# Graph-attention stage with masks, tables and flat sums placed anew, and row statistics taken whole in the tail

### Which function is being tuned?

```
h = relu(layernorm(x))
for each head:
    Wx    = h @ Ws[head] + Wb[head]
    s     = leaky_relu(Wx[v_tgt] @ a_w[:64] + Wx[v_src] @ a_w[64:] + a_b)   # slope 0.2
    alpha = segment_softmax(s, v_tgt)
    out   = segment_sum(alpha * Wx[v_src], v_tgt)
x = x + all heads side by side
h = relu(layernorm(x))          # rows of 512, input of the fourth layer
```

### What does the change do?

- Masks of even heads go to AH and those of odd heads to HT. Six masks of head 0 instead of three are made among the first tables, and they no longer wait for the end of the projection.
- The weighted features get three buffers instead of two, and run two tiles ahead. The denominators of the second table move out of the start of the stage to the second round of tables.
- The transposes of the extremes and their spreading to all partitions stand inside the projection of tile 5, at its products 4 and 10, instead of behind tiles 5 and 6.
- Flat sums of tiles 0 to 7 stand before head 0, those of 8 and 9 between heads 0 and 1; ACT stores the last two after the masks of head 2.
- DVE cuts the masks of head 2 ahead of the first `add_head`; head 0 is added before the masks of head 3.
- Row statistics are taken in the tail alone, over 512 elements, where before 384 were measured early and 128 in the tail. The tail has three groups (3, 3 and 4 tiles) instead of four (3, 3, 3 and 1).

```diff
-FLAT_SLOT = [0, 1, 2, 3, 0, 2, 1, 0, 2, 3]
+FLAT_SLOT = [0, 1, 2, 3, 0, 1, 2, 3, 2, 3]
+BEFORE_HEADS = 8
-EARLY = (4, 6, 8)
-MASKS_AT = [1, 1, 1, 1, 2, 2, 2, 2, 2, 3]
+EARLY = (1, 2, 3, 4, 5, 7)
+MASKS_AT = [1, 1, 1, 1, 1, 1, 2, 2, 2, 2]
-POST_AFTER = [9, 8, 6, 5, 3, 2]
-SPLIT = 6 * DH
+POST_AFTER = [None, 7, 6, 5, 3, 2]
+LAST_GROUPS = [[(0, 1, 3)], [(1, 1, 3)], [(2, 1, 3), (3, 1, 1)]]
...
-            home, i = (HTb, k) if h % 2 == 0 and k < 8 else (RWb, k - 8) if h % 2 == 0 else (AHb, k) if k < 9 else (RWb, 2)
+            home, i = (HTb, k) if h % 2 == 1 and k < 8 else (RWb, k - 8) if h % 2 == 1 else (AHb, k) if k < 9 else (RWb, 2)
...
                     if i in EARLY:
-                        act.wait_ge(s_wx, T)
                         excess(0, j)
                         j += 1
+                act.wait_ge(s_wx, T)
                 act.wait_ge(s_one, 1)
...
-                    if i > 0:
+                    if 0 < i <= BEFORE_HEADS:
                         store_flat(i - 1)
-                store_flat(T - 1)
                 for h in range(2, HEADS):
                     for k in range(T):
                         excess(h, k)
                     if h + 2 < HEADS:
                         load_rows(h + 2)
+                    if h == 2:
+                        for t in range(BEFORE_HEADS, T):
+                            store_flat(t)
...
-                store_projection(6)
-                store_projection(7)
+                store_projection(5)
                 dve.wait_ge(s_fac, 1)
-                for s in range(2):
...
+                denominators(1, link)
...
             def flat_tables():
 
-                store_projection(8)
-                dve.wait_ge(s_wxv, 9)
+                store_projection(6)
+                dve.wait_ge(s_wxv, 7)
                 weighted(0)
+                weighted(1)
                 for i in range(T):
-                    if i == 1:
-                        store_projection(9)
-                        dve.wait_ge(s_wxv, T)
-                    if i + 1 < T:
-                        weighted(i + 1)
+                    if i < 3:
+                        store_projection(7 + i)
+                    if i + 2 < T:
+                        dve.wait_ge(s_wxv, min(8 + i, T))
+                        weighted(i + 2)
                     dve.wait_ge(s_pr, i + 1)
                     table_low(i)
...
+                denominators(0, fl)
                 weighted(T)
+                weighted(T + 1)
...
-                while done < 2 * T:
+                while done < 3 * T:
                     masked_counts(done)
                     done += 1
                 dve.wait_ge(s_be, T)
                 dve.wait_ge(s_tab, 2 * T)
-                for h in range(HEADS - 2):
+                add_head(0, ALL_BANKS, fl)
+                for h in range(1, HEADS - 2):
                     for k in range(T):
                         masked_counts(T * (h + 2) + k)
                         if k == POST_AFTER[h]:
                             add_head(h, ALL_BANKS, fl)
-                        if h + 3 == HEADS and k > 3:
-                            early_statistics(k - 4)
                 add_head(HEADS - 2, ALL_BANKS, fl)
-                for m in range(6, T):
-                    early_statistics(m)
-                normalise_sums(lambda group: add_head(HEADS - 1, [group], fl))
+                normalise_sums(lambda groups: add_head(HEADS - 1, groups, fl))
...
-                for g, group in enumerate(BY_BANK):
+                for g, groups in enumerate(LAST_GROUPS):
...
-                        ins = nc.vector.bn_stats(stats[0:P, m, 1, :], X[0:P, m, SPLIT:D])
+                        ins = nc.vector.bn_stats(stats[0:P, m, :], X[0:P, m, :])
...
-                    layer_products(ps[:, PROJECTED[m % 3], :], m, (WG,)).then_inc(s_wx, 1)
+                    layer_products(ps[:, PROJECTED[m % 3], :], m, (WG,),
+                                   among={4: turn_extremes, 10: spread_extremes} if m == 5 else None).then_inc(s_wx, 1)
...
-                for t in range(FIRST, T):
+
+                def flat_tile(t):
+
                     if FLAT_STORED[t] > 0:
                         pe.wait_ge(s_be, FLAT_STORED[t])
                     for k in range(T):
                         ins = flat(t, k)
                     ins.then_inc(s_bt, 1)
 
+                for t in range(FIRST, BEFORE_HEADS):
+                    flat_tile(t)
+
                 for h in range(HEADS - 1):
                     if h < 2:
-                        pe.wait_ge(s_be, (8, T)[h])
+                        pe.wait_ge(s_be, (BEFORE_HEADS - 2, T)[h])
...
+                    if h == 0:
+                        for t in range(BEFORE_HEADS, T):
+                            flat_tile(t)
```

More of the change, by code:

```diff
@@ L55 @@
 ALL_BANKS = [(0, 3, 3), (3, 1, 1)]
-BY_BANK = [(0, 1, 3), (1, 1, 3), (2, 1, 3), (3, 1, 1)]
 FIRST = 3
-FLAT_SLOT = [0, 1, 2, 3, 0, 2, 1, 0, 2, 3]
+FLAT_SLOT = [0, 1, 2, 3, 0, 1, 2, 3, 2, 3]
+BEFORE_HEADS = 8
 FLAT_STORED = [max([j + 1 for j in range(t) if FLAT_SLOT[j] == FLAT_SLOT[t]], default=0) for t in range(T)]
-EARLY = (4, 6, 8)
-MASKS_AT = [1, 1, 1, 1, 2, 2, 2, 2, 2, 3]
+EARLY = (1, 2, 3, 4, 5, 7)
+MASKS_AT = [1, 1, 1, 1, 1, 1, 2, 2, 2, 2]
 MASKS_BY = [len(EARLY) + sum(MASKS_AT[:i]) for i in range(T + 1)]
-POST_AFTER = [9, 8, 6, 5, 3, 2]
-SPLIT = 6 * DH
+POST_AFTER = [None, 7, 6, 5, 3, 2]
+LAST_GROUPS = [[(0, 1, 3)], [(1, 1, 3)], [(2, 1, 3), (3, 1, 1)]]
 LN_SCALE, UNIT_SCALE = 1024.0, 32768.0
@@ L166, in gnn_kernel @@
         stat = sb("stat", [128, 2, 6], F32)
-        stats = sb("stats", [128, T, 2, 6], F32)
+        stats = sb("stats", [128, T, 6], F32)
         moments = sb("moments", [128, T, 4], F32)
@@ L239, in gnn_kernel @@
         td_big = HN[:, 7860:7940].rearrange("p (h t) -> p h t", h=HEADS)
-        td_rows = HN[:, 7940:7940 + P]
-        PR = HN[:, 8070:8070 + 2 * D].rearrange("p (u h n) -> p u h n", u=2, h=HEADS)
+        td_rows = HN[:, 7560:7560 + P]
+        PR = HN[:, 8064:8064 + 3 * D].rearrange("p (u h n) -> p u h n", u=3, h=HEADS)
         SH = HN[:, 7700:7700 + T * 65].rearrange("p (t n) -> p t n", t=T)
@@ L285, in sums_of, with tiles_of @@
             return ps[0:P, at:at + nq, 0:130 * nr].rearrange("p q (r s n) -> p q r s n", r=nr, s=2)
+        def tiles_of(groups):
+            return 3 * groups[0][0], 3 * groups[-1][0] + groups[-1][1] * groups[-1][2]
         def base_of(t):
@@ L628, in table_high @@
                 act.wait_ge(s_pr, i + 1)
-                nc.scalar.copy(table(k)[0:P, 0, :, s, 0:DH], PR[0:P, i % 2]).then_inc(s_ph, 1)
+                nc.scalar.copy(table(k)[0:P, 0, :, s, 0:DH], PR[0:P, i % 3]).then_inc(s_ph, 1)
             def store_sums(h, o):
@@ L680, in attention, with rectified @@
                         load_rows(h + 2)
-            def rectified(groups):
-                for g, (q, nq, nr) in enumerate(groups):
-                    a, b = 3 * q, 3 * q + nq * nr
+                    if h == 2:
+                        for t in range(BEFORE_HEADS, T):
+                            store_flat(t)
+            def rectified():
+                for g, groups in enumerate(LAST_GROUPS):
+                    a, b = tiles_of(groups)
                     act.wait_ge(s_var, g + 1)
@@ L733, in _ @@
                         attention()
-                        rectified(BY_BANK)
+                        rectified()
                     with act.Else():
                         wide_attention()
-                        rectified(BY_BANK)
+                        rectified()
                 else:
@@ L1111, in scores @@
                 nc.vector.tensor_copy(td_rows[0:T * HEADS, :], td_rows_p[0:T * HEADS, :]).then_inc(s_tdc, 1)
-                store_projection(5)
                 dve.wait_ge(s_all, 1)
@@ L1121, in scores, with denominators @@
                 nc.vector.tensor_tensor(fac[0:P, 0], ts, most, ALU.subtract).then_inc(s_dif, 1)
-                store_projection(6)
-                store_projection(7)
+                store_projection(5)
                 dve.wait_ge(s_fac, 1)
-                for s in range(2):
[L1126 to L1133, removed]
+                denominators(1, link)
+            def denominators(s, link):
+                big = smax[0:P]
                 homes = ((WV, 0, 0, 7), (RW, 0, 7, 9), (HN, 9600, 9, T))
+                link(nc.vector.tensor_scalar(big, fac[0:P, 1 + s], DEN, None, ALU.mult))
                 for w in range(2):
@@ L1142, in denominators @@
                             ins = nc.vector.tensor_tensor(to[:, :, 1, :, s, DH], big[:, a:b, :], to[:, :, 0, :, s, DH], ALU.subtract)
-                    if w == 0:
-                        link(ins)
-                return ins
+                    link(ins)
+                link(nc.vector.tensor_tensor(fac[0:P, 1 + s], fac[0:P, 1 + s],
+                                             sigma[0:P, :].unsqueeze(1).broadcast_to([P, T, HEADS]), ALU.mult))
             def weighted(i):
```

(73 more changed lines are left out.)

### What did one profiled run look like?

The page is one execution under the profiler, slowest core; times in us unless marked ns, Lnnn a source line. Parts: engine busy times, 40 slices in busy tenths (PEclk is TensorE's granted clock), DMA queues, the critical chain, the costliest instruction groups (busy, mean ns, idle before and its releaser), DMA issues.

```text
span 950.9 us, 15705 instructions
## 1 busy us (share of the span) xinstructions
PE 903.2 (95%) x6268; PEld 526.6 (55%) x6269; DVE 574.2 (60%) x1147; ACT 391.4 (41%) x600; POOL 19.9 (2%) x51
## 2 busy tenths in 40 slices
PE   4899999999999999999999999998999999868998
PEld 3666444454445444544454445444478999834543
DVE  7996543255625587544354435577597699984422
ACT  7451421041104111424342435367269899453200
POOL 4000000000000000000000000011000000000000
PEclk9799999999999999999999999999999999988999
DMA  5141041201090223023202220100010110082011
GB/s 213 23 68 35 2 145 45 56 1 45 1 211 2 89 56 54 14 100 56 56 1 100 55 57 2 44 1 1 15 43 29 56 56 29 2 169 46 12 45 55
DMA packets 81442, 49.66 MB, mean 52 GB/s; under 512 B 74960, under 2 KB 74960, under 8 KB 79312
## 3 DMA queue, kind: packets, MB, share of 16 engines
q1 hardware_dynamic: 80208, 43.37, 17.9%
q10 hardware_dynamic: 1152, 5.12, 1.6%
HBM read 27.46 MB, written 2.66 MB: 32 GB/s over the span
## 4 chain that ended last, share of the span: by engine, by line
PE 68%; DVE 20%; ACT 8%; issue 3%; POOL 1%; DMA 0%; DVEq 0%; ACTq 0%
PE ps L1613 35%; PE ps L1475 27%; PE ps L1713 5%; DVE AH L923 3%; DVE AH L1235 2%; DVE HN L920 2%; DVE HT L1235 1%; DVE WV L820 1%; ACT HN L510 1%; DVE HN L1257 1%; DVE HN L1254 1%; DVE HN L1261 1%; POOL HN L489 1%; DVE X L1264 1%; ACT WV L535 1%
## 5 line engine op out<-in xcount | busy, mean ns | idle before, releaser
L1475 PE MATMUL ps<-AT,HN 125*128 125x417 bf16 (+1 forms) x1680 | 308.6, 344 | 11.6 <-DVE HN L1305 9.2
L1475 PEld LDWEIGHTS ps<-AT,HN 125*128 125x128 f16 (+1 forms) x1680 | 164.2, 99 | 149.8 <-issue 9.5
L1613 PE MATMUL ps<-WV,HN 128*128 128x512 f16 x840 | 192.7, 379 | 0.6 <-DVE HN L996 0.6
L1613 PE MATMUL ps<-WV,HT 128*128 128x512 f16 x840 | 192.8, 379 | 0.2 <-DVE WV L1038 0.2
L1613 PEld LDWEIGHTS ps<-WV,HN 128*128 128x128 f16 x840 | 82.2, 98 | 99.9 <-DVE HN L996 1.1
L1613 PEld LDWEIGHTS ps<-WV,HT 128*128 128x128 f16 x840 | 81.8, 98 | 97.2 <-DVE WV L1038 0.6
L611 ACT CAST HN<-WV 128x417 f16<-128x417 f32 (+1 forms) x84 | 45.2, 538 | 174.8 <-DVE WV L989 174.8
L820 DVE SCALAR_TENSOR_TENSOR WV<-ps,unscale,BB 125x512 f32<-125x512 f32 x70 | 52.5, 750 | 104.5 <-PE ps L1613 101.6
L996 DVE TENSOR_TENSOR HN<-WV,HN 128x417 f16<-128x417 f32 (+1 forms) x84 | 49.9, 594 | 69.9 <-ACT HN L611 69.9
L989 DVE TENSOR_TENSOR WV<-ps,INV 128x417 f32<-128x417 f32 (+1 forms) x84 | 49.5, 589 | 60.1 <-PE ps L1475 56.9
L1449 PE MATMUL ps<-AH,HN 128*128 128x260 bf16 (+22 forms) x468 | 50.5, 260 | 9.4 <-DVE AH L923 9.3
(11 more groups left out here) (232 smaller groups left out, 879.0 us busy)
## 6 DMA issues: line engine op xcount, KB each, us to landing
RW<-weights SPq DMA_DIRECT2D x16, 1024.0 KB, 6.5
HN<-score_rows ACTq DMA_DIRECT2D x8, 625.0 KB, 3.8
X<-x SPq DMA_DIRECT2D x5, 512.0 KB, 6.6
out<-X SPq DMA_DIRECT2D x10, 256.0 KB, 2.0
BB<-biases SPq DMA_DIRECT2D x7, 256.0 KB, 3.6
HT<-HN SPq DMA_TRANSPOSE x70, 2.7
WV<-edges SPq DMA_DIRECT2D x1, 313.0 KB, 2.9
iota<-biases SPq DMA_DIRECT2D x1, 256.0 KB, 7.8
```

The costliest lines, as they stand in the source:

```text
L1475: ins = nc.tensor.matmul(out_ap, HP[0:P, k, w, bass.ds(128 * f, 128)], counts[0:P, k, lo:hi], start=(start and w == 0), stop=(stop and w = ...
L1613: ins = nc.tensor.matmul(out_ap, node_columns(s, w, k, m), weights16[s][:, v, k, :], start=(i == 0), stop=(i == len(pairs) - 1))
```

### How fast was the old version?

| what | us |
|---|---|
| median of 3 executions (lowest to highest) | 952.64 (952.31 to 953.05) |
| the profiled execution's own time | 953.02 |
| its span in the trace | 950.9 |
| mean granted clock of TensorE over the span | 0.984 |
| busy over the whole span: PE, DVE, ACT | 903.2, 574.2, 391.4 |
| busy from 692 to 741 us (49 us): PE, DVE, ACT | 46.99, 40.82, 40.99 |
| busy from 741 to 754 us (13 us): PE, DVE, ACT | 13.00, 7.30, 12.39 |
| busy from 754 to 818 us (64 us): PE, DVE, ACT | 64.00, 61.94, 62.15 |
| busy from 818 to 831 us (13 us): PE, DVE, ACT | 10.51, 12.69, 1.14 |
| busy from 831 to 857 us (26 us): PE, DVE, ACT | 17.10, 21.29, 14.26 |

### Did it help?

Run time went down by 0.55%.

The kernel after takes 947.78 us (median of five, 946.97 to 948.54), against 952.39 us for the kernel before in the same comparison: a ratio of 0.9945, 95% interval 0.9930 to 0.9959, so it is faster, and the medians differ by 4.6 us. Its profiled execution took 948.54 us with a span of 946.0 us (before: 950.9).

The account below looks back on a forecast made before the run. The prediction took DVE's chain from 754 us to the tail as the bound. The first tail group 8.3 us earlier, less what the tail gives back, left 5 us; the total was 952.6 - 5.4 = 947.2 us, range 944.0 to 950.4.

Parts of the forecast that it names:

- What bounds the stage: From 754 us to the tail: DVE sets the end, at 12.2 us per head against about 11.4 of TensorE.
- The start: Before the first flat sums and head 0: earlier tables remove TensorE's waits of 1.56 and 0.45 us, 2.0 us.
- The statistics: In DVE's chain ahead of the tail: early statistics, 0.47 us each, leave it.
- 3.8, 1.5 and minus 2: In the tail: ten rows' longer statistics 3.8 us, four tiles in the last group 1.5, one group fewer saves 2.
- The flat sums behind head 0: Around head 0: two flat tiles, 4.4 us each, move behind it; DVE adds head 0 at about 749, not 755 us.
- such waits: From DVE's first addition to the tail: perhaps 2 us of DVE waiting for ACT and TensorE.
- The sum: Whole kernel: 952.6 - 5.4 = 947.2 us; first tail group near 822.7, last HP tile 5 us earlier.
- 749, 34.7, 36.0 and 2: Up to the first tail group: head 0 added at 749 us, seven additions 34.7, fifty masks 36.0, waits 2 us.
- The tail and its end: In the tail: first group begins near 822.7 instead of 831.0 us, last HP tile lands near 852 instead of 857.
- The way to the other side: Later heads and tail: ACT sets the pace, DVE only 3 us earlier, lowered clock; 954 us, slower chance 0.04.
- The four late tiles: Last tail group: in the case for 954 us, its four tiles meet a lowered clock.
- the clock 2 us either way: Tail matmuls at the lower granted clock: earlier, denser work may return up to 2 us or take 2.

### Why the forecast held, and where its account was off

The main cause of the measured gain of 4.6 us is that DVE's chain lost 4.7 us of early statistics, and that the stage's tables began 2.4 us sooner; 3.0 us went back in a longer tail, the stretch from the first tail group (where DVE adds the last head for the first three tiles of nodes) to the last tile of HP, the 16-bit parts of the normalised rows. With these two parts alone on the kernel before, it took 947.56 us, where the whole change took 947.78. The new places of masks, flat sums and the first added head gave 0.5 us up to the tail.

**What bounds the stage.** The forecast said that from 754 us on DVE sets the pace, at about 12.2 us per head against 11.4 of TensorE. That DVE sets the pace holds for the kernel before: its DVE takes 76.01 us from the first added head to the first tail group, and the same 76.01 us with the start of the stage 2.37 us earlier, so nothing on the way was waiting for anything else. The 12.2 us do not hold. They are one addition, 4.95 us, and ten masks at 0.73 us, but between the first and the seventh addition stand only 50 masks in six steps: the additions begin at 755.00 and 824.12 us, 11.5 us apart on average, and 2.8 us of that stretch are early statistics. Without these it takes 66.37 us, 11.06 per head. So DVE was slower than TensorE's 11.37 us only by its statistics, and once they had left, TensorE was the slower one. The Trainium skill, in the section "Identifying the Most-Contended Engine" of its page "Perfetto Trace Analysis", takes the engine of highest occupancy for the most contended and says to optimise it first; for TensorE it does not trust the busy share of matmuls, and names that of the weight loads instead. This trace does not bear the rule out: from 754 to 818 us both shares of TensorE were 64.00 of 64 us and DVE's was 61.94, and yet shortening DVE's chain by statistics alone made the kernel 2.2 us faster.

**The start.** Two waits of TensorE, 1.56 and 0.45 us, were to vanish for 2.0 us. With this part alone the first tail group came 2.37 us sooner. Counted by starts, the first wait cost 1.73 us (the flat sums begin 29.10 us behind the origin instead of 30.83) and the second 0.63 (from their first product to head 0 TensorE needs 45.58 us instead of 46.21). The term was 0.4 us too small.

**The statistics.** They were to leave the chain at 0.47 us each; with the statistics moved and nothing else changed, the first tail group came 4.70 us sooner. Ten rows in one piece cost 0.62 us each as their steps stand instead of 0.23, which makes 3.9 us, and since the tail grew by 3.0 us (28.38 against 25.35 us), one group fewer gave back 0.9 of it. The forecast's terms were 3.8, 1.5 and minus 2, a sum of 3.3; measured are 3.0. Measuring a row in two pieces costs DVE little more than in one (0.70 against 0.62 us), so splitting was sound only as long as the early piece fell into idle time of DVE. It did not: six pieces stood among the last masks and four behind the seventh added head, all ahead of the tail. The durations of 283, 552 and 682 ns for 128, 384 and 512 elements lie on a line of 1.04 ns per element with about 150 ns on top. The Trainium skill, page "VectorE: DVE Perf Modes", in the section on the TRN2 errata, gives for a copy a measured fixed term of about 150 cycles, with VectorE's clock at 0.96 GHz; that makes, as an estimate, 156 ns. The trace agrees, for another operation.

**The flat sums behind head 0.** This step is the one that the forecast had wrong, under a total that came out right. With two flat tiles moved behind head 0, DVE was to add head 0 at 749 us instead of 755, and the forecast let the first tail group move with it. DVE did add it at 750.14 us. But with all ten flat sums put back before head 0, the first added head came 2.4 us later and the first tail group only 0.4 us. The reason is a floor just below, a time before which another engine lets nothing end: once the statistics are out, DVE needs 66.4 us from its first addition to that of head 6, and TensorE needs 68.19 us for heads 1 to 6 from 750.16 us on. Having begun at 750.14, DVE can't add head 6 before 818.35 us, 1.8 us later than its own work asks. It spent this time in two places. It caught up with ACT, which could make the masks of head 3 only as TensorE used those of head 1: the last three were cut 1.23 us apart instead of 0.72, which cost about 1.3 us. And it waited for TensorE at head 6, 0.4 us. With the early statistics put back into the kernel after, the first of these remains: the first added head was 2.47 us sooner than without the new places, the first tail group 0.96 us. The forecast had 2 us for such waits, against 1.96 measured (DVE takes 73.28 us over a stretch of 71.32); it should have drawn from them that the earlier start is worth little.

In the kernel with the two main parts and without the new places, head 0 begins at 736.85 us, and seven heads of 11.37 us (68.19 over 6) put the end of head 6 at 816.4, where DVE reads its sums at 817.70, 1.3 us behind. In the kernel after that lag is gone, but TensorE pays 0.68 us to wait for the store of flat tile 9. What is left is 0.5 us at the first tail group, and none that could be seen at the mean.

**The sum.** The forecast's terms up to the first tail group, 749, 34.7, 36.0 and 2, make 821.7 us, where it wrote 822.7; and its 5.0 us at the last HP tile became 5.4 in the total, with no term for the 0.4. Measured were 750.14 for the first addition, 71.3 instead of 70.7 for the work and 2.0 for the waits, 823.42 in all. So the slip of 1.0 us stood in for a first addition that came 1.1 us later than forecast. That the forecast ended 0.6 us from the measured time is in part luck.

**The tail and its end.** The first tail group was expected at 822.7 us and began at 823.42; the last HP tile was expected at about 852 us, and DVE's last piece of it begins at 851.73, where before it was 856.30. What follows up to the fourth layer's first mean took between 3.1 and 3.9 us in the seven traces. That did not go with the number of groups: 3.19 and 3.94 us with a last group of four tiles, 3.07 and 3.69 with one of a single tile. It gave or took up to 0.9 us, and its cause is open; one execution of each kernel can't tell.

**The way to the other side.** ACT was to set the pace through the later heads. It was busy for 60.70 of 64 us there and its masks made DVE wait (1.0 us behind head 0's addition), but the chain does not pass through it. The four late tiles did run at a mean granted clock of 0.88 in part (846 to 852 us), but the chain to the last HP tile passes through DVE and ACT and not through them. Behind the mean, where the forecast allowed the clock 2 us either way, the kernel after got back 0.58 us.

**What isn't settled.** The times alone do not tell the two-part kernel from the whole change (947.56 and 947.78 us; by the ratios, 0.9962 and 0.9945, the gains are 3.6 and 5.2 us, but their intervals, 0.9948 to 0.9976 and 0.9930 to 0.9959, overlap); that they end alike rests on the traces, which put the last HP tile of the whole change 0.51 us earlier than that of the two-part kernel and its mean of the fourth layer 0.24 us later. Masks in swapped memory and six instead of three early masks were not tried alone. All new places together gave 0.51 us at the first tail group without early statistics and 0.96 us with them; of the 0.51, all but 0.11 came with the flat sums. Each of these numbers comes from one trace of each kernel.

### What carries over to other kernels?

When three engines are within a few per cent of each other, an engine's work is worth taking off only down to the next engine's floor: add up what is left on each from a common point to a common point, and take the later end. Work done early is free only if it falls into idle time of its engine; if the chain of waits shows no gap on that engine, moving the work ahead of the last results delays them by all of it. To judge parts of a change that are worth 1 or 2 us of 950, count in each trace from a mark just ahead of the change to one just behind it, not over the span.

### What did the runs show of the hardware?

TensorE's granted clock in the tail fell after gaps. In the kernel after it had been idle for 5.54 us, waiting for the first HP tiles, when it began 18 products at 835.21 us, which took 5.98 us; the windows of busy time (PE, PEld, DVE, ACT, POOL, then granted clock, DMA share, GB/s) give a mean granted clock of 0.66 there:

```profile
835.00:846.00 11.00, 8.01 (x24) 3.38 (x25) 10.20 (x34) 4.31 (x7) 0.00 (x0) 0.66 0.96 146
```

A granted clock of 1.00 is 2.4 GHz and its lower level is 1.2 GHz, so a mean of 0.66 is mostly the lower one. In the kernel before, 18 such products took 5.54 us after 4.55 us of idle time, and 3.36 us after 0.92 us of it, at a granted clock of 1.00. A longer gap did not cost more each time: after 6.19 us of idle time they took 4.88 us in the kernel with the tail alone changed. Little came of the slow products in the tail: in the kernel after, TensorE then waited 2.77 us for the next HP tiles anyway.

The clock showed in the time behind the tail. The 60 products that follow the fourth layer's first mean took 10.78 us at a mean granted clock of 1.00 in two of the seven traces (both parts without the new places; flat sums first), and 12.46 to 13.76 us at 0.86 to 0.78 in the others. These 3 us from one trace to another are as much as each part of the change is worth, and are one more reason to compare the traces at points ahead of them. Whether they belong to a kernel or to a single execution, one trace of each can't tell.
